# Attention step: values moved behind the query, inverse and division of the sums moved into the same step

**Profile.** The page is one execution under the profiler, slowest core; times in us unless marked ns, Lnnn a source line. Parts: engine busy times, 40 slices in busy tenths (PEclk is TensorE's granted clock), DMA queues, the critical chain, the costliest instruction groups (busy, mean ns, idle before and its releaser), DMA issues. The chain is left out here.

```text
span 1851.3 us, 24453 instructions
## 1 busy us (share of the span) xinstructions
PE 1795.0 (97%) x9232; PEld 1434.0 (77%) x9232; DVE 1344.4 (73%) x2067; ACT 1094.2 (59%) x1611; POOL 783.7 (42%) x608
## 2 busy tenths in 40 slices
PE   7789999999999999999999999977999999999999
PEld 6667777777777777777777777755888888888887
DVE  6577777777777777777777777657688778768855
ACT  5376676676676766766766666645445445444542
POOL 4244545544445455445455454441233233332332
PEclk9899999999999999999999999998999999999999
DMA  9600110311101311201211011032111211211101
GB/s 325 196 23 18 52 59 17 98 41 46 63 29 41 92 41 52 69 15 55 62 59 64 29 41 47 27 117 86 46 46 46 92 46 46 92 46 46 69 24 46
DMA packets 84229, 115.82 MB, mean 63 GB/s; under 512 B 24080, under 2 KB 32656, under 8 KB 84112
## 3 DMA queue, kind: packets, MB, share of 16 engines
q1 hardware_dynamic: 78464, 105.87, 17.5%
q10 hardware_dynamic: 5648, 8.39, 1.2%
HBM read 72.30 MB, written 41.94 MB: 62 GB/s over the span
## 5 line engine op out<-in xcount | busy, mean ns | idle before, releaser
L725 POOL TENSOR_TENSOR e_l<-e,e_h 128x512 fp32r<-128x512 f32 x256 | 325.3, 1293 | 600.9 <-ACT e_h L679 600.9
L779 DVE TENSOR_TENSOR res<-px,inv 64x512 f32<-64x512 f32 x128 | 89.0, 695 | 278.9 <-ACT inv L689 278.9
L50 PE MATMUL pq<-x_h,wq_h 128*128 128x512 f32 x512 | 215.8, 422 | 1.5 <-DVE x_l L763 1.4
L50 PE MATMUL py<-wo_h,o_h 128*128 128x512 f32 x500 | 201.5, 403 | 4.9 <-POOL o_l L729 4.9
L51 PE MATMUL pq<-x_l,wq_h 128*128 128x512 f32 x512 | 201.8, 394 | 0.0
L52 PE MATMUL pq<-x_h,wq_l 128*128 128x512 f32 x512 | 201.0, 393 | 0.0
L51 PE MATMUL py<-wo_l,o_h 128*128 128x512 f32 x500 | 198.6, 397 | 0.0
L52 PE MATMUL py<-wo_h,o_l 128*128 128x512 f32 x500 | 198.5, 397 | 0.0
L686 ACT ACTIVATE inv<-px 64x512 f32<-64x512 f32 x128 | 75.9, 593 | 184.7 <-PE px L597 184.7
L729 POOL TENSOR_TENSOR o_l<-o,o_h 128x512 fp32r<-128x512 f32 x128 | 166.3, 1300 | 4.5 <-ACT o_h L693 4.5
L774 DVE TENSOR_REDUCE nmax<-pg 128x8 fp32r<-128x1024 f32 x128 | 157.0, 1226 | 5.3 <-PE pg L559 1.5
(11 more groups left out here) (189 smaller groups left out, 4631.3 us busy)
## 6 DMA issues: line engine op xcount, KB each, us to landing
rows<-in_x_dram SPq DMA_DIRECT2D x16, 1024.0 KB, 5.8
xr<-in_x_dram SPq DMA_DIRECT2D x64, 256.0 KB, 2.9
x_scratch<-xr SPq DMA_DIRECT2D x64, 256.0 KB, 2.0
out_dram<-res SPq DMA_DIRECT2D x15, 1024.0 KB, 5.1
x<-x_scratch SPq DMA_DIRECT2D x12, 1024.0 KB, 7.6
rows<-x_scratch SPq DMA_DIRECT2D x4, 1024.0 KB, 7.5
wraw<-in_L_xattn_Wk_dram SPq DMA_DIRECT2D x2, 1024.0 KB, 9.5
wraw<-in_L_xattn_Wv_dram SPq DMA_DIRECT2D x2, 1024.0 KB, 9.3
```

The lines of the kernel that those rows point to most:

```text
L50: nc.tensor.matmul(out, w_h, x_h, start=first, stop=False)
L725: nc.gpsimd.tensor_tensor(e_l[:, h, :], e32[:, h, :], e_h[:, h, :], ALU.subtract).then_inc(el_done, 1)
L779: nc.vector.tensor_tensor(res0[DH:P, :], px[DH:P, 0, :], inv0[DH:P, :], ALU.mult)
```

**Timings so far.**

| what | before |
|---|---|
| median of 3 runs (lowest, highest) | 1852.74 us (1852.06, 1854.19) |
| profiled execution, its time and its span | 1853.04 us, span 1851.3 us |
| granted TensorE clock, mean | 0.99 |
| PE, DVE, ACT, POOL busy over the span | 97%, 73%, 59%, 42% |
| PE busy in the stretch 500 to 900 us, all in part 2 | 400.00 of 400.00 us |
| ACT, sums' inverse: L686 and L689, mean of one | 593 ns, 632 ns |
| POOL, e_l of one half: L725, mean of one | 1293 ns |

**Reference program.**

```python
def _layernorm(x, axis=-1, eps=1e-05):
    ...
    return (x - m) / jnp.sqrt(v + eps)
...
        a = jnp.einsum('bmhd,bnhd->bhmn', qw, kw) / jnp.sqrt(jnp.float32(QSIZE))
        a = jnp.where(key_mask[:, None, None, :], a, -jnp.inf)
        a = jax.nn.softmax(a, axis=-1)
        o = jnp.einsum('bhmn,bnhd->bmhd', a, vw).reshape(B, M, HEADS * KSIZE)
        return o @ Wo + bo
...
            r = jax.nn.sigmoid(jnp.einsum('btc,dc->btd', xr, W_r))
            k = jnp.einsum('btc,dc->btd', xk, W_k)
            k_act = jnp.square(jax.nn.relu(k))
            out = r * jnp.einsum('btc,dc->btd', k_act, W_v)
...
    x = x + _L0_xattn_ref(_layernorm(x, axis=-1), ctx_1024, ctx_1024, mask_BxS2_bf1, ...)
    x = x + _L0_ffn_ref(_layernorm(x, axis=-1), ...)
```

**Change tried.** In each step TensorE does the values of unit s right behind the query of s+3, ahead of the output piece and the transpose of the maxima. ScalarE does `sum_inverse_seed(s)` in step s, behind the high parts and the normalisation and ahead of `max_hi`; before it did that of s-1 first in the step. VectorE does `divide(s)` in step s, behind `maxima`, `x_lo` and `q_lo` and ahead of `residual`; before it did that of s-1 ahead of `maxima`. The functions themselves and their waits are the same.

```diff
--- before.py
+++ after.py
@@ -628,6 +628,8 @@
                         guard(u)
                     if s + AHEAD < UNITS:
                         query(s + AHEAD)
+                    if 0 <= s < UNITS:
+                        values(s)
                     i = output_at(s)
                     if i is not None:
                         if i:
@@ -641,8 +643,6 @@
                     g = maxima_group(s)
                     if g is not None:
                         max_transpose(g)
-                    if 0 <= s < UNITS:
-                        values(s)
                 pe.wait_ge(x1_done, UNITS - TT)
                 pe.wait_ge(ql_done, UNITS)
                 pe.wait_ge(exp_done, UNITS)
@@ -696,8 +696,6 @@
                     x_hi(0, c)
                 for s in range(-AHEAD, UNITS + OUT_LAG - TT):
                     T, p = place(s)
-                    if 0 <= s - 1 < UNITS:
-                        sum_inverse_seed(s - 1)
                     if 0 <= s < UNITS:
                         exponentials(s)
                     if s + AHEAD < UNITS:
@@ -712,6 +710,8 @@
                         if p in (1, 2):
                             normalise(act, T + 1, 2 * p - 2)
                             normalise(act, T + 1, 2 * p - 1)
+                    if 0 <= s < UNITS:
+                        sum_inverse_seed(s)
                     g = maxima_group(s)
                     if g is not None:
                         max_hi(g)
@@ -804,14 +804,14 @@
                         statistics(dve, T + 2, p - (PAIRS - 2))
                     if p == 1 and 0 <= T < TILES - 1:
                         rstd_newton(dve, T + 1)
-                    if 0 <= s - 1 < UNITS:
-                        divide(s - 1)
                     if 0 <= s + AHEAD - 1 < UNITS:
                         maxima(s + AHEAD - 1)
                     for c in x_chunks(s):
                         x_lo(T + 1, c)
                     if s + AHEAD < UNITS:
                         q_lo(s + AHEAD)
+                    if 0 <= s < UNITS:
+                        divide(s)
                     i = output_at(s)
                     if i is not None:
                         residual(i, py[:, :])
```

**Effect.** The changed kernel takes 2020.68 us (median of 4 runs, 2017.71 to 2021.74) against 1852.40 us for the kernel before on the same chip: ratio 1.09, 95% interval 1.0885 to 1.0914. It is 168 us slower. The forecast was 1990 us, in the range 1965 to 2015.

A forecast was written before the change was run, and what follows sets the result against it. TensorE (PE), without holes in the attention part, was taken as the bound: 1852.7 + 58 (e_l) + 56 (maxima's copy) + 18 (x transposes) = 1985 us, plus a little for pipeline restarts: 1990 us, range 1965 to 2015.

The forecast's parts named there:

- The direction: Sign forecast for the whole kernel: slower, chance 0.97; faster 0.02; within 0.2% 0.01.
- the main cause: In the attention part PE has no hole, so every wait brought into its queue is paid in full.
- e_l awaited: Values' sixth matmul, reading e_l's second half, waits about 0.45 us for GpSimd in each of 128 steps: 58 us.
- The maxima's copy uncovered: Behind the maxima's transpose, PE stands 0.85 to 0.9 us for ScalarE's copy in every second step: 64 times, 56 us.
- Steps with x transposes (p = 3 and 4): One has the copy behind two x copies and the inverse, 0.75 us; the other awaits x_l, 0.45: 18 us, 15 tiles.
- the plain 0.85: PE's wait for the maxima's copy with nothing between transpose and next scores: 0.85 to 0.9 us in every second step.
- the restart of the pipeline: A little time added behind each PE wait, taking the summed 1985 us to 1990 us.
- PE never waited for the o values before: In the kernel before, PE never awaited the o values, so having them earlier buys nothing.

**Why the prediction was wrong.**

**The direction and the main cause were right.** TensorE (PE) had no hole in the steady steps of the attention part, so each new wait in its queue is paid in full. Nearly the whole loss is such waits. (A step handles one of the eight head pairs of a tile of 512 tokens, and p = 0 to 7 is its place in the tile. ScalarE copies the maxima, which PE has transposed, before the next scores can start. e_l is the low part of the exponentials, which GpSimd computes.) The larger part is the wait of the scores for ScalarE's copy of the maxima, which the values used to cover: worked out from the steps, (0.85 + 0.85 + 2.0 + 1.68) us in each of 15 tiles of eight steps and 4 x 0.85 in the last, about 84 of the 168 us. The second is the wait of the values' sixth matmul for GpSimd's e_l: 0.47 us x 128 = 60 us. With the product with e_l left out, so that PE did not wait for it, the kernel took 1963.8 us, 57 less than 2020.7; with the transpose of the maxima put between the halves of the output, 1992.6 us; with both, and the small Newton instructions of VectorE (128x4, for the layer norm of the next tile) moved a step earlier, 1900.4 us. Of the 48 us left, 23 are the copy's wait in p = 3, 10 that in p = 1 and 9 the first eight steps.

**e_l awaited, forecast 58 us: right.** The hole is 0.45 us in the step looked at, and leaving the wait out gave 57 us. In p = 5 half of it was another wait, for the division of the step before.

**The maxima's copy uncovered, forecast 0.85 to 0.9 us, 64 times, 56 us: right for the steps p = 5 and 7.** From the start of the transpose to PE's next start 1.09 us passed, 0.24 before. In p = 1 and 3 the copy came later still.

**Steps with x transposes (p = 3 and 4), forecast 0.75 and 0.45 us, 18 us in all: right in the sum.** p = 3 has 0.83 us more in the copy than the plain 0.85. In p = 4 0.33 us more pass ahead of the scores, of which only 0.24 are the wait for x_l, the low part of the transposed x: 17 us over 15 tiles.

**The step that failed: the sum ended there, with 5 us added for the restart of the pipeline, and the wait for the copy in p = 1 was taken to be the plain 0.85 us.** I had followed ScalarE's queue ahead of the copy only in p = 3. In p = 1 it also holds the two normalisations of the next tile, and they wait for VectorE's Newton instructions. The change made VectorE come to these later, behind the division and the residual and beside GpSimd's subtractions. Three instructions of 128x4 took 1.15 to 1.22 us each and not 0.16 (with PE's part of the change alone, where the division kept its old place, they took 0.16), and the copy came 1.16 us later than in p = 5: 17 us over 15 tiles. The run that moved them to the end of p = 0 took 1995.4 us, 25 less, with the same ScalarE work ahead of the copy in the same order, and the wait in p = 1 was the plain one (1.09 us from the transpose's start). What ScalarE does ahead of the copy is not free either: with the e_l wait gone, the transpose between the halves of the output and the Newton instructions early, p = 1 still had 0.67 us more than before.

**What else was left out.** After some of the longest holes PE's granted clock fell from 1.00 to 0.50: eight steps behind p = 1 or p = 3 have about 0.95 us more, 8 us. The first eight steps lost 16 us where eight later ones lose 10: 6 us more. The first output matmul of an even step comes 0.09 us later, 48 times: 4 us; this goes with the e_l wait and was gone without it. With these, 60 + 54 + 17 + 17 + 8 + 6 + 4 = 166 us of the measured 168. Together with p = 1 that is 35 us where 5 were allowed, and the range ended 6 us too early.

**Whose part of the change costs.** With TensorE's part alone the kernel took 2055.7 us. The inverse and the division in the same step thus give 35 us back on balance: they keep the values, once these stand behind the query, from waiting for px, the one buffer that values write (106.5 us of waits on the division in that run). But they have a price in p = 1 and p = 3, which took 10.67 and 11.17 us without them and 11.44 and 11.95 with them: the inverse stands ahead of the copy (the kernel of 1900.4 us took 1887.5 with the copy put ahead of the inverse in p = 3), and the late division puts the Newton instructions beside GpSimd. Nothing in the change pays for the values' new place. The forecast held that PE never waited for the o values before; it did once, 4.9 us at the end of the attention part, and the time from the last scores to the first transpose of the feed-forward part is only 0.6 us shorter after the change.

**What to carry to other kernels.**

When PE is without holes, look at what each block of matmuls covers before moving it: the values covered a 0.6 us copy and the exponentials' tail at no cost, and a block moved forward needs its operands earlier while what followed it loses its cover. Then follow the queue of the engine that feeds the exposed wait in every kind of step, not only in a typical one; what stands ahead of the copy differed in p = 1, 3, 5 and 7, and with it the wait (2.25, 1.92, 1.09 and 1.09 us from the transpose's start). Small instructions that were free where an engine's neighbour was idle may cost seven times as much at another place.

**What the runs showed of the hardware.**

VectorE instructions with only four columns that began inside a GpSimd instruction lasted until that one ended: 1.15, 1.22 and 1.20 us in a row against 0.16, 0.17 and 0.16 with GpSimd idle. All their operands are in SBUF. One that began within 0.02 us of the GpSimd instruction kept its 0.15 us. Instructions of 128x512 that read one operand from PSUM kept their 0.69 us beside the same GpSimd work. The Trainium skill, "SBUF — State Buffer", section "Who interferes with whom", says that a VectorE instruction with two SBUF inputs contends with a GpSimd instruction that reads SBUF, that `tensor_scalar` can contend too, and that the one that comes second blocks until the first is done. By that rule, the trace agrees: in the run with the Newton instructions moved, the one that began at 655.50 inside a GpSimd instruction ended at 656.57 with it (655.27 + 1.29), and the next took 0.16 us. The wait is paid once for each GpSimd instruction, so a chain of dependent small instructions beside a chain of subtractions pays it each time.

The division's 128x512 instruction with two SBUF inputs took 1.22 us beside GpSimd against 0.69, and GpSimd's two subtractions 2.96 against 2.54, in the run with TensorE's part alone. They waited in turn: the division's instruction began inside the first subtraction and ended 0.55 us behind it, and the second subtraction, begun meanwhile, took 1.71 us and not 1.29. So both sides can be longer.

PE's clock fell after a wait of 1.84 us: granted 0.50, the 1.2 GHz level, from 687.0 to 690.4, with matmuls 0.43 us apart against 0.23 at full clock. It fell behind 6 of 14 such waits of p = 1 and 2 of 14 of p = 3 (1.5 us), behind 3 of 14 of p = 1 where these were 2.3 us (no wait for e_l), and behind none of p = 1 once they were shortened to 0.7 us or split into two of 0.7 and 0.87 us. The Trainium skill, "TensorE: Matmul & The Clock Gate", section "What's actually happening", has the clock gated down to 1.2 GHz when the array has been idle; the rows show that level here, after a hole shorter than 2.3 us between two starts. What decides between the six tiles and the other eight these runs do not tell.
